# A decoder layer with two expert layers on one core: experts of the third layer chosen while the second runs

## Chip, cores, metric

One Trainium2 chip, one core. The metric is the device time of one execution in microseconds, lower is better. The same inputs are used in every run.

## The reference

Input: x, 4 x 256 tokens of 256 numbers (1024 tokens), token ids, and weights. Three layers, each added to its own input:

- x = x + A(norm(x)), where A normalises again, does causal attention with one head of 256 and adds its own input.
- x = x + E(norm(x)). The expert e of a token is given by its id (4 experts, known from the start). With the expert's matrix W (256 x 256): y = (silu(h W^T) * (h W^T)) W^T.
- x = x + M(norm(x)). The logits are h G^T with 12 columns; the two largest choose two of 12 experts, each with 160 inner numbers (w1, w3 up, w2 down), and their softmax weights mix the two results.

norm(x) takes off each token's mean and divides by the root of its variance + 1e-5; everything is float32.

## The kernel before, in words

Everything is written by hand for five engines with semaphores: PE (TensorE), DVE (VectorE), ACT (ScalarE), POOL (GpSimd) and SP (issues transfers). P = 128 tokens make a tile; NT = 8 token tiles lie on the partitions.

**First layer.** Four sequences b = 0 to 3 pass through transposes, keys, scores, softmax and `attend`. DVE adds the result to the input (x1_sb, L564), takes moments (L493 to L498), POOL computes the inverse root (`inverse_root`, L387), DVE writes the normalised rows (`normalise`, L504), and SP stores them in DRAM (h_rows, L327).

**Routing.** Tokens are sorted by expert into tiles of 128 slots. A one-hot matrix is counted by PE, DVE turns the counts into slots (`slot_ranks`, L612 to L639, then `slot_rows`, L666 to L684), PE multiplies the 0/1 matrices at_row and at_tile into a table (`slot_table`, L1160), and DVE makes of it the row numbers src and dest (`slot_tables`, L693 to L703) and the expert of each tile (`tile_experts`). For the second layer (R2: two halves of 7 tiles, 14 tiles) this is done during attention. For the third (R3: 2 x 8 columns of choices, 27 tiles) it stands between the layers.

**Expert blocks.** `expert_tensor`, `expert_vector`, `expert_scalar` and `route_by_slot` run a pipeline over the tiles i: POOL gathers 128 rows (L410), PE transposes them (L1180), DVE copies (rowsT, L715), PE does the first product, ACT silu (L1002), DVE the product with the factor (prod_sb, L732), two steps later PE transposes it (L1191, L1200), ACT copies (prodT, L992), PE does the second product, ACT copies rows_out (L1008), POOL scatters them to DRAM (y_rows, L417). Each engine works strictly in its written order. PE's order in a step i: transposes of product i-2, transposes of rows i+1, first product i, second product i-2. All products go through `product` (L1045). POOL's order: gathers 0 to 7, then one scatter and one gather in turn; a gather j waits until PE has transposed rows j-4. In the second layer ACT and DVE also split w2's rest into a high and a low part, expert by expert (L1017, L862).

**Between the layers.** When the scatters of a half have landed, SP loads the token rows y2 (L333, eight loads); DVE adds them (L798 for the first half, inside the last steps of the second layer, L805 for the second), PE transposes each token tile (L1300), ACT copies it, PE multiplies with the 12 gate columns (gate_mid, mean taken off), DVE takes the two best (`best_two`, L837 and L839), then the routing above over all 16 columns of choices at once. Meanwhile the third normalisation (DVE `late_shift` L822, ACT `third_norm` L1021) goes to DRAM (L338). `stay_warm` (L1056) issues idle bf16 matmuls. POOL's first gather of the third layer waits for the stored rows (s_h3_out) and for src (s_ready).

**End.** After the last of 27 scatters SP loads y3, DVE mixes the two choices, SP stores.

## Time and profile before

| | us |
|---|---|
| median of 3 runs | 188.78 (187.78 to 189.31) |
| the profiled execution's own time | 188.34 |
| its span in the profile | 186.6 |

All times below are microseconds from the start of the span. A row of the timeline gives an instruction's start and length; "xN" merges N of them; what stands in brackets is how long the engine idled before and who released it. Matmuls are pipelined, so the time that one takes from the next is the distance of their starts, not the length. A float32 matmul stands as two instructions. The granted PE clock is 1.00 at 2.4 GHz and 0.50 at 1.2 GHz.

### The profile page before, as it was taken

Reading aid. Unit: us, or ns where it says so; the run is one execution under the profiler, and the core shown is the slowest. Engines: PE = TensorE matmul, PEld = TensorE weight load, DVE = VectorE, ACT = ScalarE, POOL = GpSimd, SP = SyncE. Lnnn points to the kernel's source line nnn. Section 1 sums busy time; section 2 is a strip of 40 time slices with the busy share of each in tenths; the row PEclk is TensorE's granted clock in tenths of the full one; section 3 lists DMA queues with packets and bytes.
Section 4 is the critical chain, followed back from the end, with each engine's and each line's share of the span. In section 5 each row is a group of like instructions: output and inputs, shape, how many; then the busy total and the mean of one; then the engine's idle time right before and its main releaser. Section 6 shows DMA issues by size and latency. Waiting matters only on the chain.

```text
span 186.6 us, 3282 instructions
## 1 busy us (share of the span) xinstructions
PE 154.5 (83%) x880; PEld 121.4 (65%) x880; DVE 110.9 (59%) x436; ACT 69.2 (37%) x196; POOL 96.8 (52%) x117
## 2 busy tenths in 40 slices
PE   7899989976799999977699889999999988982000
PEld 5688868854688886866589557777776666661000
DVE  4555787877555667656895075665565554550264
ACT  0546736361466566523230014433433333332000
POOL 6422010165778776811143776877877778776000
PEclk9999999999999999999799999999999999999555
DMA  5899999214433337143110233323323323323595
GB/s 206 269 453 423 385 274 208 88 40 135 130 99 113 97 106 225 56 146 110 56 58 4 84 112 88 112 88 111 115 91 108 104 95 114 105 94 112 177 301 197
DMA packets 13008, 27.49 MB, mean 147 GB/s; under 512 B 2296, under 2 KB 9472, under 8 KB 12480
## 3 DMA queue, kind: packets, MB, share of 16 engines
q1 hardware_dynamic: 8320, 15.35, 24.7%
q0 software_dynamic: 3936, 10.75, 18.1%
q10 hardware_dynamic: 736, 1.19, 1.7%
q8 instruction: 8, 0.13, 0.3%
q14 instruction: 8, 0.07, 0.1%
HBM read 18.76 MB, written 8.52 MB: 146 GB/s over the span
## 4 chain that ended last, share of the span: by engine, by line
PE 49%; DMA 17%; POOL 12%; DVE 10%; issue 7%; SPq 2%; ACT 1%; DVEq 0%; POOLq 0%
PE bank L1045 32%; POOL y_rows L417 6%; POOL rows_in L410 5%; PE bank L1056 5%; DMA rows_in<-h_rows,r_src 4%; DMA y_rows<-rows_out,r_dest 4%; PE bank L1180 3%; DMA xh_sb<-y_rows 3%; DMA y_sb<-y_rows 3%; PE bank L1121 2%; PE bank L1191 2%; DMA x_sb<-in_x 1%; PE bank L1200 1%; PE bank L1082 1%; SPq L343 1%
## 5 line engine op out<-in xcount | busy, mean ns | idle before, releaser
L410 POOL DMA_INDIRECT rows_in<-h_rows,r_src x41 | 40.2, 981 | 18.3 <-issue 10.4
L417 POOL DMA_INDIRECT y_rows<-rows_out,r_dest x41 | 40.5, 987 | 14.4 <-issue 10.1
L1045 PE MATMUL bank<-w_sb,rowsT 128*128 x108 | 34.0, 437 | 0.8 <-DVE rowsT L719 0.6
L732 DVE TENSOR_TENSOR prod_sb<-silu_sb,bank 128x160 f32<-128x160 f32 (+1 forms) x41 | 14.6, 355 | 29.2 <-ACT silu_sb L1002 29.2
L1002 ACT ACTIVATE silu_sb<-bank 128x160 f32<-128x160 f32 (+1 forms) x41 | 13.5, 330 | 44.1 <-PE bank L1045 44.0
L1056 PE MATMUL bank<-warm_bf 128*128 128x256 bf16 x162 | 23.5, 303 | 1.2 <-DVE warm_bf L470 1.2
L1045 PEld LDWEIGHTS bank<-w_sb,rowsT 128*128 128x128 f32 x108 | 18.4, 190 | 5.6 <-issue 1.3
L1008 ACT ACTIVATE rows_out<-bank 128x256 f32<-128x256 f32 x41 | 15.7, 383 | 16.8 <-PE bank L1045 15.9
L1180 PE MATMUL bank<-ident,rows_in 128*128 128x128 f32 x82 | 16.4, 283 | 5.2 <-DMA rows_in<-h_rows,r_src 3.8
L715 DVE COPY rowsT<-bank 128x256 f32<-128x256 f32 x39 | 16.5, 422 | 7.1 <-PE bank L1180 6.6
L1056 PEld LDWEIGHTS bank<-warm_bf 128*128 128x128 bf16 x162 | 17.6, 110 | 4.6 <-DVE warm_bf L470 1.2
L387 POOL TENSOR_TENSOR rstd<-vareps,pow_half 128x2 f32<-128x2 f32 x8 | 5.9, 743 | 27.2 <-DVE vareps L498 16.9
L1045 PE MATMUL bank<-w2a_sb,prodT 128*128 x54 | 17.5, 406 | 0.4 <-DVE restT L726 0.4
L1180 PEld LDWEIGHTS bank<-ident,rows_in 128*128 128x128 f32 x82 | 9.5, 141 | 9.2 <-DMA rows_in<-h_rows,r_src 8.9
L1045 PE MATMUL bank<-ctx_sb,prodT 128*128 x56 | 14.6, 385 | 0.0
L1045 PE MATMUL bank<-ctx_sb,rowsT 128*128 x56 | 14.5, 381 | 0.0
L1045 PEld LDWEIGHTS bank<-w2a_sb,prodT 128*128 128x128 f32 x54 | 8.1, 188 | 8.2 <-issue 8.0
L992 ACT ACTIVATE prodT<-bank 128x128 f32<-128x128 f32 (+1 forms) x41 | 12.6, 308 | 1.2 <-PE bank L1200 1.2
L1045 PE MATMUL bank<-w2r_sb,restT 128*128 x27 | 12.7, 469 | 0.0
L1191 PE MATMUL bank<-ident,prod_sb 128*128 128x128 f32 x41 | 11.3, 275 | 1.1 <-DVE prod_sb L732 0.7
L1045 PEld LDWEIGHTS bank<-ctx_sb,prodT 128*128 128x128 f32 x56 | 9.7, 189 | 2.9 <-ACT prodT L992 0.4
L1045 PEld LDWEIGHTS bank<-ctx_sb,rowsT 128*128 128x128 f32 x56 | 9.6, 191 | 0.7
(159 smaller groups left out, 251.9 us busy)
## 6 DMA issues: line engine op xcount, KB each, us to landing
w_sb<-in_w_t SPq DMA_DIRECT2D x1, 3840.0 KB, 14.7
y_sb<-y_rows SPq DMA_DIRECT2D x8, 256.0 KB, 5.1
w2a_sb<-in_w_lo_t SPq DMA_DIRECT2D x1, 1536.0 KB, 21.8
y_sb<-in_w_hi_t SPq DMA_DIRECT2D x4, 384.0 KB, 21.9
ctx_sb<-in_ctx_t SPq DMA_DIRECT2D x1, 1024.0 KB, 6.0
h_rows<-xn_sb SPq DMA_DIRECT2D x4, 256.0 KB, 3.0
xh_sb<-y_rows SPq DMA_DIRECT2D x8, 128.0 KB, 3.2
h_rows<-h_sb SPq DMA_DIRECT2D x4, 256.0 KB, 3.0
```

Of the source, the lines that this page charges most:

```text
L387: pool.tensor_tensor(rstd[:, n, b * TB:(b + 1) * TB], vareps[:, n, b * TB:(b + 1) * TB], pow_half[:, 0, :], ALU.pow).then_inc(s_rstd[n], 1)
L410: pool.indirect_dma_start(out=rows_in[:, j % 4, :], out_offset=None, in_=blk.src[j * len(blk.src) // blk.tiles], in_offset=bass.IndirectOf ...
L417: pool.indirect_dma_start(out=blk.dst, in_=rows_out[:, j % 4, :], in_offset=None, out_offset=bass.IndirectOffsetOnAxis(ap=blk.routing.dest ...
L715: dve.tensor_copy(rowsT[:, mj % 2, :, :], bank[mj % 2][:, 0:D]).then_inc(blk.s_rowsT_sb, 1)
L732: dve.tensor_tensor(prod_sb[:, m % 2, 0:blk.width], silu_sb[:, m % 2, 0:blk.width], bank[2 + m % 2][:, factor0:factor0 + blk.width], ALU.m ...
L992: act.activation(prodT[:, m % 2, 0:n // P, :], bank[4 + m % 2][:, 0:n], ACT.Copy).then_inc(blk.s_prodT_sb, 1)
L1002: act.activation(silu_sb[:, m % 2, 0:blk.width], bank[2 + m % 2][:, 0:blk.width], ACT.Silu).then_inc(blk.s_silu, 1)
L1008: act.activation(rows_out[:, (m + 2) % 4, :], bank[6 + m % 2][:, 0:D], ACT.Copy).then_inc(blk.s_y, 1)
L1045: ins = pe.matmul(dst, a, c, start=(k == 0), stop=(k == len(lhs) - 1))
L1056: pe.matmul(dst[:, 0:S], warm_bf[:, 0:P], warm_bf[:, :], start=True, stop=True)
L1180: ins = pe.transpose(bank[m % 2][:, k * P:(k + 1) * P], cols(rows_in[:, m % 4, :], k), ident[:, :])
L1191: pe.transpose(dst[:, 0:P], src[:, 0:P], ident[:, :])
```

## The change

The 12 gate columns G are put beside the second layer's weights, so that both products of a tile deliver a part of the third layer's logits, in slot order:

- In front of each expert's W stand the gate columns: the first product of a tile (L1238 in the new file) has 268 columns instead of 256; the first 12 are h G. ACT multiplies them by the token's standard deviation, which each stored row carries as a 257th number (gate_in, L1190).
- Behind W stand W^T G, also 12 columns (second product: 268 columns). They are computed by the kernel: PE transposes the weights back (`weights_back`, 16 transposes, L1465), ACT copies them (ctx_back, 4 copies of 128 x 512), and PE multiplies in step 1 of the second layer (`gate_behind_second`, 16 products of one 128 x 128 matrix with 12 columns, 32 instructions).
- DVE adds the two parts for each of the 14 tiles and takes the two best there (`best_two`).
- The choices are turned from slot order to token order by PE (`select_by_token`) with 0/1 matrices row_at that `rows_at` transposes; DVE keeps the right column (`choices_by_token`).
- Ranks in an expert are made in two groups of 8 columns, one per half; the first group's choices, ranks and rows are done in steps 9 to 13 of the second layer, the second group's behind it. POOL builds five of the 16 at_row matrices, DVE eleven.
- A gather j of the second layer waits for gate_in of tile j-4 instead of its transposes.
- w2's rest is split in one piece instead of twelve and spread by 16 small transfers within SBUF.
- The second residual of the first half moves behind the last steps of the layer, the sums of the second half behind the choice of tiles; their loads are shared by SP and ACT (half each). The whole third normalisation is ACT's.

How the order moves. PE around step 2 of the second layer, before (L1191 and L1200 transpose the first tile's product, L1045 is the first product of tile 2):

```order
L1191 MATMUL bank<-ident,prod_sb 128x128 [waits x2_prod]
L1200 MATMUL bank<-ident,prod_sb 128x128
L1180 MATMUL bank<-ident,rows_in 128x128 [waits x2_rowsT_sb,x2_in3]
L1180 MATMUL bank<-ident,rows_in 128x128
L1045 ISA [waits x2_prod,x2_rowsT_sb]
L1045 MATMUL bank<-ctx_sb,rowsT 128x256
```

PE at the same place after the change (the same transposes are L1388, L1397 and L1371, the product is L1238):

```order
L1483 MATMUL bank<-ident_bf,r_at_row 128x128 x4
L1238 MATMUL bank<-gate_mid,h_sb 128x12 [waits s_x1,s_gate_mid,s_ctx_back_sb]
L1238 MATMUL bank<-gate_mid,h_sb 128x12 x15
L1388 MATMUL bank<-ident,prod_sb 128x128 [waits s_row_at_sb,x2_prod]
L1397 MATMUL bank<-ident,prod_sb 128x128
L1371 MATMUL bank<-ident,rows_in 128x128 [waits x2_rowsT_sb,x2_in3]
L1371 MATMUL bank<-ident,rows_in 128x128
L1238 ISA [waits s_gate_in,x2_prod,x2_rowsT_sb]
L1238 MATMUL bank<-ctx_sb,rowsT 128x268
```

The 16 gate products and the 4 of `rows_at` now stand ahead of the transposes of tile 0's product, and so of everything behind them on PE.

DVE behind the second layer, before: the sums of the second half (L805) come first, the ranks later.

```order
L805 TENSOR_TENSOR x_sb<-x_sb,xh_sb 128x256 [waits s_y2_in4]
L805 TENSOR_TENSOR x_sb<-x_sb,xh_sb 128x256 [waits s_y2_in5]
L809 BN_STATS stats<-x_sb 128x6 [waits s_x2]
L805 TENSOR_TENSOR x_sb<-x_sb,xh_sb 128x256 [waits s_y2_in6]
L809 BN_STATS stats<-x_sb 128x6 [waits s_x2]
```

DVE there after the change: the sums of the second half (L866) stand behind the ranks and the choice of tiles (L975 to L984).

```order
L942 SCALAR_TENSOR_TENSOR r_row_of<-group_tile,group_rank 128x8
L969 TENSOR_TENSOR r_start<-r_end,r_ntile 128x12
L883 SCALAR_TENSOR_TENSOR shift<-meanvar,rstd 128x2
L975 TENSOR_TENSOR group_pick<-group_hot,r_start 128x192
L979 TENSOR_REDUCE group_start<-group_pick 128x16
L981 TENSOR_TENSOR r_tile_of<-group_tile,group_start 128x16
L984 TENSOR_TENSOR r_at_tile<-iota_slot,r_tile_of 128x16x27
L866 TENSOR_TENSOR x_sb<-x_sb,xh_sb 128x256 x2
```

What feeds the third normalisation, the last thing stored before the third layer's gathers, is now at the end of DVE's queue.

The core of the diff:

```diff
+        X2 = ExpertBlock("x2", R2, [ctx_sb[:, k, :, 0:G + D] for k in range(KD)], E2, G, D,
+                         [ctx_sb[:, k, :, G:G + D + G] for k in range(KD)], h2_dram, D + 1, y2_dram)
...
+            sp.dma_start(ctx_sb[:, :, :, G:G + D], ctx_t).then_inc(s_ctx, 16)
...
+            sp.wait_ge(s_w2_low, 1)
+            for q in range(4):
+                part = w2_high if q < 2 else w2_low
+                for g in range(4):
+                    sp.dma_start(w2r_sb[q * F3R:(q + 1) * F3R, g * E3Q:(g + 1) * E3Q, :].bitcast(F32),
+                                 part[g * F3R:(g + 1) * F3R, :, :].bitcast(F32)).then_inc(s_w2r, 16)
...
+                        pool.wait_ge(s_gate_in if blk is X2 else blk.s_rowsT, j - 3)
...
+            def first_rows(cs):
+                for c in cs:
+                    pool.wait_ge(R3.s_slots, 1)
+                    pool.tensor_scalar(R3.at_row[:, c, :], iota_bf[:, :], R3.row_of[:, c:c + 1], None,
+                                       ALU.is_equal).then_inc(R3.s_rows_pool, 1)
+            first_rows(range(0, 3))
+            inverse_root(3, 0)
+            inverse_root(3, 1)
+            first_rows(range(3, ROWS_POOL))
             for b in range(BH, B):
                 inverse_root(3, b)
+            pool.wait_ge(R3.s_rows_pool, ROWS_POOL)
...
+                dve.tensor_tensor(dst[:, ts, D], vareps[:, n, ts], rstd[:, n, ts], ALU.mult).then_inc(s_norm[n], 1)
...
+                    dve.wait_ge(s_ctx, 16)
+                    dve.wait_ge(s_gate_mid, 1)
+                    for k in range(KD):
+                        dve.tensor_copy(ctx_sb[:, k, :, 0:G], gate_mid[:, k:k + 1, :].to_broadcast([P, E2, G])).then_inc(s_ctx_gate, 1)
...
+            def best_two(j):
+                dve.wait_ge(X2.s_y, j + 1)
+                dve.tensor_tensor(logit[:, j, :], bank[6 + j % 2][:, D:D + G], gate_in[:, j, :], ALU.add).then_inc(s_logit, 1)
+                dve.wait_ge(s_logit, j + 1)
+                dve.max(slot_val[:, j, :], logit[:, j, :]).then_inc(s_max8, 1)
+                dve.wait_ge(s_max8, j + 1)
+                dve.max_index(slot_idx[:, j, :], slot_val[:, j, :], logit[:, j, :]).then_inc(s_idx8, 1)
+            def choices_by_slot(g):
+                js = slice(g * NT2H, (g + 1) * NT2H)
+                dve.wait_ge(s_idx8, (g + 1) * NT2H)
+                dve.tensor_copy(choice[:, g, 0:TOPK, :].rearrange("p k j -> p j k"), slot_idx[:, js, 0:TOPK]).then_inc(s_choice, 1)
+                dve.tensor_tensor(choice[:, g, TOPK, :], slot_val[:, js, 0], slot_val[:, js, 1], ALU.subtract).then_inc(s_choice, 1)
+            def choices_by_token(g):
+                ts = slice(g * NT // HALVES, (g + 1) * NT // HALVES)
+                dve.wait_ge(s_select, g + 1)
+                for q in range(PICKS):
+                    dve.tensor_tensor(chosen_x[:, g, :, q, :], select_psum[g].rearrange("p (c q j) -> p c q j", c=NT // 2, q=PICKS)[:, :, q, :],
+                                      R2.at_tile[:, ts, 2, g * NT2H:(g + 1) * NT2H], ALU.mult).then_inc(s_picked, 1)
+                dve.wait_ge(s_picked, PICKS * (g + 1))
+                step3(dve.tensor_reduce(chosen[:, g, :, :], chosen_x[:, g, :, :, :].rearrange("p c q j -> p q c j"), AX.X, ALU.add))
...
+            def rank_group(g):
+                step3(dve.tensor_tensor(group_hot[:, g, :, :], iota_slot[:, 0:E3].rearrange("p (e o) -> p e o", o=1).to_broadcast([P, E3, CG]),
+                                        chosen[:, g, 0:TOPK, :].rearrange("p (o k) t -> p o (k t)", o=1).to_broadcast([P, E3, CG]),
+                                        ALU.is_equal))
+                join3()
+                dve.tensor_tensor_scan(flat(group_cum[:, g, :, :]), flat(group_goes_on[:, :, :]), flat(group_hot[:, g, :, :]), 0.0,
+                                       ALU.mult, ALU.add).then_inc(R3.s_onehot, 1)
+            def pick_rank(g):
+                dve.wait_ge(R3.s_counts, g + 1)
+                dve.tensor_tensor(flat(group_pick[:, g, :, :]), R3.in_rank[g], flat(group_hot[:, g, :, :]), ALU.mult).then_inc(R3.s_ranked, 1)
+                dve.wait_ge(R3.s_ranked, g + 1)
+                step3(dve.tensor_reduce(group_rank[:, g, :], group_pick[:, g, :, :].rearrange("p e c -> p c e"), AX.X, ALU.add))
...
+            def second_pick():
+                dve.wait_ge(R3.s_counts, 2)
+                step3(dve.tensor_scalar(R3.ntile_x[:, :], R3.totals, 1.0 / P, (P - 1) / (2.0 * P), ALU.mult, ALU.add))
+                pick_rank(1)
...
+            def between(i):
                 if i == 0:
                     normalise(2, h2_sb, x1_sb, B - 2)
                     moments_2(B - 1)
                 if i == 1:
                     normalise(2, h2_sb, x1_sb, B - 1)
+                if i == 13:
+                    pick_rank(0)
+                if i >= 3:
+                    best_two(i - 3)
+                if i == 11:
+                    choices_by_token(0)
...
+                if i == 1:
+                    dve.wait_ge(s_ctx_product, 1)
+                    dve.tensor_copy(ctx_sb[:, :, :, G + D:G + D + G],
+                                    bank[6][:, 384:384 + KD * E2 * G].rearrange("p (k e g) -> p k e g", k=KD, e=E2)).then_inc(s_ctx_gate, 1)
...
+                if i == 9:
+                    choices_by_slot(0)
+                if i == 11:
+                    rank_group(0)
+                if i == 12:
+                    first_carry()
+                if i == 13:
+                    first_rows()
+                if i == 14:
+                    second_residual(0)
...
+            best_two(NT2 - 1)
+            choices_by_slot(1)
+            second_residual(1)
+            choices_by_token(1)
+            rank_group(1)
+            late_shift(0)
+            rows_by_column(range(ROWS_POOL, CG))
+            second_pick()
+            late_shift(1)
+            choose_tiles()
...
+            for b in range(BH, B):
+                for t in range(b * TB, (b + 1) * TB):
+                    late_sum(t)
+                for t in range(b * TB, (b + 1) * TB):
+                    late_stats(t)
+                late_variance(b)
+                if b == BH:
+                    payload()
+                    rows_by_column(range(CG, CG + 4))
+                    late_shift(b)
+            rows_by_column(range(CG + 4, TOPK * NT))
             late_shift(B - 1)
-            tile_experts(R3, slot_tables(R3, slot_rows(R3, n)))
-            dve.tensor_tensor(gap[:, :], top_val[:, :, 0], top_val[:, :, 1], ALU.subtract).then_inc(s_gap, 1)
-            dve.wait_ge(s_gap, 1)
-            dve.tensor_tensor(gap[:, :], gap[:, :], rstd[:, 3, :], ALU.mult).then_inc(s_gap, 1)
+            choice_tables()
+            third_experts()
...
+            for e in range(E2):
+                act.wait_ge(s_ctx_back, e + 1)
+                act.activation(ctx_back[:, e, :, :, :], bank[BACK[e]][:, :], ACT.Copy).then_inc(s_ctx_back_sb, 1)
...
+                        if blk is X2:
+                            act.activation(gate_in[:, i, :], bank[2 + m % 2][:, 0:G], ACT.Copy,
+                                           scale=rows_in[:, m, D:D + 1]).then_inc(s_gate_in, 1)
+                        act.activation(silu_sb[:, m % 2, 0:blk.width], bank[2 + m % 2][:, blk.gates:blk.gates + blk.width],
+                                       ACT.Silu).then_inc(blk.s_silu, 1)
...
+            X2.scattered(act, NT2)
+            for t in range(NT // 2 + TB, NT):
+                act.dma_start(y2_sb[:, t, :], y2_rows[:, t, :]).then_inc(s_y2_late[t], 16)
...
+            def weights_back(es):
+                pe.wait_ge(s_ctx, 16)
+                for e in es:
+                    if e == E2 - 1:
+                        pe.wait_ge(R2.s_ready, 1)
+                    for o in range(KD):
+                        for i in range(KD):
+                            ins = pe.transpose(bank[BACK[e]][:, (o * KD + i) * P:(o * KD + i + 1) * P],
+                                               ctx_sb[:, i, e, G + o * P:G + (o + 1) * P], ident[:, :])
+                    ins.then_inc(s_ctx_back, 1)
+            def gate_behind_second():
+                pe.wait_ge(s_ctx_back_sb, E2)
+                pe.wait_ge(s_gate_mid, 1)
+                pe.wait_ge(s_x1, TB * B)
+                for k in range(KD):
+                    for e in range(E2):
+                        at = 384 + (k * E2 + e) * G
+                        product(bank[6][:, at:at + G], [ctx_back[:, e, o, k, :] for o in range(KD)],
+                                [gate_mid[:, o, :] for o in range(KD)], s_ctx_product if (k, e) == (KD - 1, E2 - 1) else None)
+            def rows_at(h):
+                for c in range(NT // 2):
+                    ins = pe.matmul(bank[4 + h][:, c * P:(c + 1) * P], R2.at_row[:, h * NT // 2 + c, :], ident_bf[:, :],
+                                    start=True, stop=True)
+                ins.then_inc(s_row_at, 1)
+            def select_by_token(g):
+                pe.wait_ge(s_choice, 2 * (g + 1))
+                n = PICKS * NT2H
+                for c in range(NT // 2):
+                    ins = pe.matmul(select_psum[g][:, c * n:(c + 1) * n], row_at[:, g * NT // 2 + c, :],
+                                    choice[:, g, :, :].rearrange("p q j -> p (q j)"), start=True, stop=True)
+                ins.then_inc(s_select, 1)
+            def rank_counts(g):
+                pe.wait_ge(R3.s_onehot, 1 if g == 0 else 3)
+                if g == 0:
+                    pe.wait_ge(s_const, 11)
+                rank = R3.in_rank[g]
+                hot = group_hot[:, g, :, :].rearrange("p e c -> p (e c)")
+                cum = group_cum[:, g, :, :].rearrange("p e c -> p (e c)")
+                pe.matmul(rank, upto_bf[:, :], hot, start=True, stop=False)
+                ins = pe.matmul(rank, ones_bf[:, :], cum, start=False, stop=(g == 0))
+                if g == 1:
+                    pe.matmul(rank, ones_bf[:, :], group_carry[:, :, :].rearrange("p e c -> p (e c)"), start=False, stop=True)
+                    pe.matmul(R3.totals, ones_bf[:, :], group_cum[:, 1, :, CG - 1], start=True, stop=False)
+                    ins = pe.matmul(R3.totals, ones_bf[:, :], group_cum[:, 0, :, CG - 1], start=False, stop=True)
+                ins.then_inc(R3.s_counts, 1)
+            def second_layer_extras(i):
+                if i in (0, 1):
+                    rows_at(i)
+                if i == 1:
+                    gate_behind_second()
+                if i == 10:
+                    select_by_token(0)
+                if i == 12:
+                    rank_counts(0)
...
+            weights_back(range(2, 4))
+            pe.wait_ge(s_ctx_back_sb, 3)
+            pe.wait_ge(s_ctx_gate, KD)
...
+            expert_tensor(X2, second_layer_extras)
+            pe.wait_ge(s_gate_in, NT2)
+            stay_warm(bank[2], 6)
+            select_by_token(1)
+            stay_warm(bank[2], 8)
+            rank_counts(1)
+            stay_warm(bank[2], 30)
             slot_table(R3)
-            stay_warm(bank[6], 42)
-            for s in (s_w13, s_w2a):
-                pe.wait_ge(s, 16)
-            pe.wait_ge(s_w2_low, E3)
+            stay_warm(bank[2], 20)
```

## Rows read from the trace of the kernel before

**Rows 1.** Page of the profile: the chain that ended last, shares of the span.
```profile
PE 49%; DMA 17%; POOL 12%; DVE 10%; issue 7%; SPq 2%; ACT 1%; DVEq 0%; POOLq 0%
```
**Rows 2.** Chain that ended last, in order of time: start us, length us, what.
```profile
35.72 2.15 DMA h_rows<-xn_sb
...
78.35 2.42 DMA y_rows<-rows_out,r_dest
...
81.18 3.95 DMA xh_sb<-y_rows
...
101.72 2.85 DMA rows_in<-h_rows,r_src
```
**Rows 3.** Timeline of POOL: start, length, engine, line, operation, count [idle before <-releaser].
```profile
38.77 1.20 POOL L410 DMA_INDIRECT rows_in<-h_rows,r_src  x1 [3.85 <-DMA h_rows<-xn_sb]
...
101.72 1.11 POOL L410 DMA_INDIRECT rows_in<-h_rows,r_src  x1 [2.80 <-DVE r_src L703]
...
112.63 1.00 POOL L417 DMA_INDIRECT y_rows<-rows_out,r_dest  x1 [1.01 <-ACT rows_out L1008]
...
169.39 0.96 POOL L417 DMA_INDIRECT y_rows<-rows_out,r_dest  x1 [0.53 <-ACT rows_out L1008]
```
**Rows 4.** Timeline of PE in the second layer.
```profile
46.10 0.28 PE L1191 MATMUL bank<-ident,prod_sb 128*128 128x128 f32 x1
...
47.89 1.06 PE L1045 MATMUL bank<-ctx_sb,rowsT 128*128 x4
...
52.59 1.03 PE L1045 MATMUL bank<-ctx_sb,rowsT 128*128 x4
...
63.49 1.03 PE L1045 MATMUL bank<-ctx_sb,rowsT 128*128 x4
64.36 1.04 PE L1045 MATMUL bank<-ctx_sb,prodT 128*128 x4
...
72.00 1.03 PE L1045 MATMUL bank<-ctx_sb,rowsT 128*128 x4
```
**Rows 5.** Timeline of PE between the layers: gate products, idle matmuls.
```profile
78.32 0.51 PE L1045 MATMUL bank<-gate_mid,x2T_sb 128*128 128x12 f32 x4
78.69 0.42 PE L1300 MATMUL bank<-ident,x_sb 128*128 128x128 f32 x2
...
99.70 4.75 PE L1056 MATMUL bank<-warm_bf 128*128 128x256 bf16 x42
```
**Rows 6.** Timeline of DVE from the end of the second layer on.
```profile
72.72 0.69 DVE L798 TENSOR_TENSOR x_sb<-x_sb,xh_sb 128x512 f32<-128x512 f32 x1 [0.32 <-DMA xh_sb<-y_rows]
...
74.53 0.42 DVE L732 TENSOR_TENSOR prod_sb<-silu_sb,bank 128x256 f32<-128x256 f32 x1
...
80.50 0.17 DVE L837 MAX8 top_val<-bank 128x8 f32<-128x12 f32 x1
...
80.87 0.16 DVE L837 MAX8 top_val<-bank 128x8 f32<-128x12 f32 x1
...
95.98 2.30 DVE L684 TENSOR_SCALAR r_at_row<-iota_bf,r_row_of 128x128 bf16<-128x128 bf16 x12
```
**Rows 7.** Group of DVE by form: count | busy us, mean ns of one | idle before.
```profile
L634 DVE TENSOR_TENSOR r_rank<-r_rank,r_onehot 128x192 f32<-128x192 f32 x1 | 0.4, 357 | 0.0
```
**Rows 8.** Timeline of ACT: table load, and the last normalisation of the third layer.
```profile
39.83 1.28 ACT L1002 ACT_TABLE_LOAD   x1
...
94.57 1.09 ACT L1021 ACTIVATE h_sb<-x_sb,shift,rstd 128x256 f32<-128x256 f32 x2 [4.04 <-DVE shift L822]
```
**Rows 9.** Windows: stretch, length, PE PEld DVE ACT POOL busy (x), PE clock, DMA, GB/s.
```profile
90.50:91.00 0.50, 0.49 (x3) 0.44 (x4) 0.28 (x3) 0.03 (x1) 0.10 (x1) 0.51 0.00 0
93.00:93.50 0.50, 0.50 (x4) 0.38 (x3) 0.45 (x2) 0.00 (x0) 0.00 (x0) 0.50 0.00 0
...
169.40:172.00 2.60, 0.00 (x0) 0.00 (x0) 0.00 (x0) 0.34 (x1) 1.93 (x2) 1.00 0.29 101
172.50:173.00 0.50, 0.00 (x0) 0.00 (x0) 0.00 (x0) 0.00 (x0) 0.00 (x0) 0.50 0.08 25
```

385 lines of the change are left out of this document (216 added, 169 removed).

## The prediction, made before the change was run

> **What bounds the kernel now.** I read the chain that ended last first, as a table of shares and then piece by piece in time; then the timelines of each engine where the chain leaves it, and the windows for PE's clock. PE has half of the chain [rows 1], but not evenly. In the third layer POOL sets the pace: from its first gather at 101.72 to the issue of the last but one of its 54 transfers at 169.39 it works almost without a gap, 1.29 us for each; only its first scatter waits for PE's side, 1.01 us at 112.63 [rows 3]. So what counts of everything earlier is when that first gather starts, and whether PE then delivers the first tile as fast as now (10.9 us from first gather to first scatter). The rest behind is POOL's and does not change.
>
> Up to 101.72 the chain is: PE through the second layer, the last scatter (its transfer starts with its issue at 78.35 and takes 2.42), four loads of y2 (81.18, 3.95 long), DVE's sums, then logits, ranks and table [rows 2]. That last stretch, from 85.13 to 101.72, is what the change shortens: half of the choices are ready before the layer ends, and the other half does not need y2 any more.
>
> **Part 1: the start of the second layer, +2.2 us on PE.** Before, PE has the transposes of tile 0's product at 46.10 and starts the first product of tile 2 at 47.89 [rows 4]. Now the weights are turned back first (16 transposes, and ACT's four copies, the third of which PE awaits). Most of it fills PE's waits for the first rows; I hold PE back by 0.4, to 46.5. Then come the 32 gate instructions. A row shows four of this kind, 12 columns each, from 78.32 to the next instruction at 78.69, 0.09 each [rows 5]: 2.9 us; with a little for pauses, PE is through at 49.6. Transposes 0.45, so tile 2's product starts at 50.05 instead of 47.89. ACT's table load, 1.28 [rows 8], was behind the softmax and idle; it now stands between gate_in and silu of tile 0. Silu of tile 0 then ends at about 46.9, ahead of PE's 49.6: nothing, as long as the gate products cover it. The two copies of gate columns on DVE, the constants on POOL and the factor column (four tiny instructions) lie in idle time.
>
> **Part 2: through the second layer.** From 52.59 to 72.00 tiles follow at 2.18 us (19.41 for nine, the last without its transposes, 0.22). One product of 256 columns takes 0.87 (63.49 to 64.36) [rows 4]; 268 columns make it 0.91, so a tile takes 2.265. Select in step 10 is 8 small instructions, 0.72, and the counts 0.2. Tile 13's product starts at 50.05 + 11 x 2.265 - 0.22 + 0.9 = 75.65 (before 72.00). Its product on DVE follows after the matmuls, gate_in (0.2) and silu: 77.35 to 77.75. Before, it was 74.53 and was itself held up by a residual on DVE [rows 6]. Gathers now wait for gate_in, some 1.2 us later in PE's order, so POOL's seventh goes about 3 us later; from there POOL needs 2.57 for a gather and a scatter and ends its gathers at 69; by 2.85 from issue to landing [rows 2], rows come at least 1 us before PE wants them. The last scatter goes at 80.5 instead of 78.35.
>
> **Part 3: DVE's queue behind it, 17.3 us.** From 77.75 DVE is never idle by my count. A residual with its moments takes 1.81 (72.72 to 74.53). A maximum with its index: 0.37 (80.50 to 80.87), with the added sum 0.57. A row matrix: 0.19 (12 in 2.30) [rows 6]. A form of 192 numbers takes 0.36 [rows 7], the maximum of 12 takes 0.17, so one of 96 lies between, 0.26; each that waits for the one before adds 0.03. Until the second half's choices stand by slot: first_rows 0.5, three best_two 1.7, two residuals 3.6, two conversions 0.3, which makes 83.85 (the select on PE lies beside the second residual). Then choices by token 0.65, one-hot and scan 0.65, three row matrices 0.6, second_pick 1.65, choose_tiles 1.65 and a shift, 89.15. The four last loads landed by 87. Then twice sums, moments and variance 1.87 each, payload 0.53, eight row matrices 1.5, and two shifts: 95.05.
>
> **Part 4: who is last now.** The table follows at once: matmul, three conversions, src at about 96. But the third normalisation of the last tiles starts only at 95.2 on ACT and takes 1.09 [rows 8]: 96.3. From the end of a normalisation over the store (2.15) to POOL's gather passed 3.05 in the second layer (35.72 to 38.77) [rows 2, 3]. So the first gather goes at 99.4 instead of 101.72, 2.3 us earlier. The stall on ranks goes; the stored rows are late next.
>
> **Part 5: PE's clock at the start of the third layer, +1.3 us.** Before, 42 idle matmuls filled 4.75 us until the rows came [rows 5]. Now 20 follow the table, 2.3 us from 95.3 on; the rows land at 99.4 + 2.85 = 102.25, 4.7 us after they end. PE did its last work just ahead of 169.4; its clock stood at 1.00 up to 172.0 and at 0.50 from 172.5. Behind the gate products and a pause it was at 0.51 from 90.5, and still at 0.50 up to 93.5 though PE was busy throughout [rows 9]. So I expect PE at 1.2 GHz for the first 3 to 5 us. The first two products (1.1 each) and four pairs of transposes then take double, partly while PE would have waited for rows anyway: bounds are 0 (clock stays) and 2.5, near the rows 1.3. POOL's first scatter waits for that in full. The Trainium skill (TensorE: Matmul & The Clock Gate, "HAM oscillation") warns of just this: a wait for a transfer between bursts makes the next burst start slow. By that rule the whole slow start is to be had; the rows above agree. Without it the sum would be 2.3 faster.
>
> **Sum.** -2.3 + 1.3 = -1.0: the profiled execution's 188.34 becomes 187.3. The median lies 0.44 above that execution, so I forecast 187.8 for the median. 1% is 1.9 us, about what a measurement of this kernel can tell from no change: faster by over 1% begins at 186.9, slower at 190.7.
>
> **Bounds.** Part 1: 1.5 (PE's waits take more) to 3.4 (32 x 0.11). Part 3: 15.8 to 19.3, since it sums some 75 small instructions and takes each hand-over to PE and POOL as free. The 16 small transfers within SBUF run beside gathers at 51 to 59; no row shows such, the margin of 1 us in part 2 must hold them: 0 to 0.5, taken as 0. The lighter load of w2's rest gains nothing, no one waits for it. Gathers of 257 numbers have no row; see the last rival.
>
> **Rivals.**
>
> A, the clock holds or DVE's queue is a little shorter: -2.3 or better, 186.5. For it: PE does get 20 warm matmuls and DVE's short instructions overlap in places. Against it: the rows on the clock. Chance 0.31.
>
> B, the clock also falls in the gate products of step 1, which load PE hardly (12 columns each), as it fell behind the gate products of before. Then PE is slow for some 3.4 us at the start of a layer that PE paces: +1.7, sum +0.7, 189.5. Against it: PE had next to nothing to do between 46.10 and 47.89 either, and the four instructions after it took 1.06, full speed [rows 4]. Chance 0.16.
>
> C, the slower side: DVE's queue. It now carries the choices and the sums one behind the other, and the sums, which end in the stored rows, are last. Nine hand-overs stand in it (best_two waits for ACT, choices for PE's select, counts, four roots of POOL, which builds five row matrices in between). If each costs 0.3 to 0.4, 3 us are added, sum +2.0, 190.8. It turns the forecast to slower from 1.0 us on. For it: part 3 prices all of them at nothing. Against: by my count each releaser is done before DVE comes to it. Chance 0.09.
>
> D, rows of 1028 bytes. If POOL's issue of a gather takes double for rows that are not a round size, its pair of 2.57 becomes 3.5 and POOL paces the second layer: six pairs more cost 5.8, sum +4.8, 193.6. All gathers and scatters in the rows are of 1024 bytes and take 0.96 to 1.2 [rows 3], so nothing speaks for it. The Trainium skill (DMA: Bandwidth & Descriptors, "How a descriptor splits into AXI transactions") says that a descriptor which does not start at a round address fetches an extra piece; by that the landing would take a little longer, not the issue, and the margin of 1 us holds it. Chance 0.04.
>
> **How the numbers follow.** Forecast 0.40, A 0.31, B 0.16, C 0.09, D 0.04. The forecast's own spread is 0.9 each way, so a little of it is over the line at 186.9 (0.06), and most of A (0.28). Faster 0.34, same 0.54, slower 0.12. The range takes A with a shorter queue (185.3) up to C's price (190.6).
>
> **What would show it.** Right: tile 2's first product at about 50 and tile 13's near 75.7; the last scatter near 80.5; no idle time over 0.3 on DVE from 78 to 95; POOL's first gather of the third layer released by the stored rows, at 99.4; granted clock 0.50 in the first microseconds of the third layer and some 12 us from first gather to first scatter. Wrong: the first gather released by src (then ranks still are last); a clock of 1.00 there (A); DVE idle on PE or POOL (C); gathers over 1.3 us (D); PE waiting in the second layer for rows or silu, which would say that the table load or the wait for gate_in isn't hidden.

## The result, and the profile after

| | before | forecast | after |
|---|---|---|---|
| median, us | 188.6 (187.78 to 189.31, 4 runs) | 187.8 | 195.59 (195.2 to 196.06, 4 runs) |
| the profiled execution's own time | 188.34 | 187.3 | 195.2 |
| its span | 186.6 | | 193.4 |
| first product of tile 2, second layer | 47.89 | 50.05 | 53.34 |
| first product of tile 13 | 72.00 | 75.65 | 82.13 |
| last scatter of the second layer | 78.35 | 80.5 | 88.07 |
| POOL's first gather of the third layer | 101.72 | 99.4 | 105.86 |
| its first scatter | 112.63 | 111.6 | 118.74 |
| its last scatter | 170.66 | 169.7 | 178.37 |

After to before is 1.0373, 95% interval 1.0324 to 1.0423: slower, and outside the forecast's range. Medians are over all executions and ratios leave disturbed ones out (the profiled ones of e7, c1 and f1 below are among them, so that only stretches of these are compared, and two of e8's four, so that it has no ratio); the two need not agree to the last tenth. The forecast's column for the third layer follows from part 5 and the sum.

The page of after, the shares of the chain that ended last, by engine:

```profile
PE 50%; DMA 16%; POOL 13%; DVE 9%; issue 7%; ACT 2%; SPq 1%; POOLq 0%; DVEq 0%; ACTq 0%
```

Nearly the shares of before [rows 1]; the shares don't show where 6.8 us of span came from. The timelines do. PE in the second layer, after (the columns are those of the timelines of before; L1371 are row transposes, L1388 those of a product, L1238 every product):

```profile
43.88 0.65 PE L1371 MATMUL bank<-ident,rows_in 128*128 128x128 f32 x4 [1.25 <-ACT h_sb L1169]
45.01 1.17 PE L1238 MATMUL bank<-ctx_sb,rowsT 128*128 x4 [0.48 <-DVE rowsT L778]
...
47.09 0.44 PE L1371 MATMUL bank<-ident,rows_in 128*128 128x128 f32 x2 [0.69 <-DMA rows_in<-h_rows,r_src]
...
48.50 4.11 PE L1238 MATMUL bank<-gate_mid,h_sb 128*128 128x12 f32 x32
52.45 0.45 PE L1388 MATMUL bank<-ident,prod_sb 128*128 128x128 f32 x1
...
53.34 1.99 PE L1238 MATMUL bank<-ctx_sb,rowsT 128*128 x4
...
57.76 1.40 PE L1238 MATMUL bank<-ctx_sb,rowsT 128*128 x4
...
60.34 1.07 PE L1238 MATMUL bank<-ctx_sb,rowsT 128*128 x4
...
67.08 0.44 PE L1371 MATMUL bank<-ident,rows_in 128*128 128x128 f32 x2
67.35 1.10 PE L1238 MATMUL bank<-ctx_sb,rowsT 128*128 x4
...
70.06 1.07 PE L1238 MATMUL bank<-ctx_sb,rowsT 128*128 x4
...
82.13 1.07 PE L1238 MATMUL bank<-ctx_sb,rowsT 128*128 x4
```

Against [rows 4] the reader is to see four things. The first transposes wait 1.25 for ACT's copy of the weights, and tile 0's product is at 45.01 (43.33 before). The gate products begin at 48.50 and take 4.11. The four instructions of a product take 1.99 at 53.34 instead of 1.07. And from tile 4 on the pace is 2.25 a tile, but not at tiles 7 and 8 (67.35, 70.06). The windows say why the products take double (length, then busy time of PE, PEld, DVE, ACT, POOL; granted PE clock; DMA share; GB/s):

```profile
50.00:52.00 2.00, 2.00 (x18) 2.00 (x18) 0.01 (x1) 0.33 (x1) 0.28 (x1) 0.90 0.69 208
52.00:54.00 2.00, 2.00 (x9) 1.89 (x10) 0.68 (x2) 0.38 (x1) 0.00 (x0) 0.50 0.09 33
54.00:56.00 2.00, 2.00 (x5) 1.47 (x5) 0.06 (x2) 0.55 (x2) 0.09 (x1) 0.50 0.00 0
56.00:58.00 2.00, 2.00 (x8) 1.65 (x7) 1.24 (x2) 0.77 (x2) 0.86 (x1) 0.50 0.21 41
58.00:60.00 2.00, 2.00 (x9) 1.59 (x9) 1.14 (x6) 0.55 (x2) 0.00 (x0) 0.89 0.60 152
```

PE is busy in all of it, yet its clock stands at 0.50 (1.2 GHz) from 52 to 58. POOL, after, the second layer's late gathers, its last scatter, and the third layer's first gather, first scatter and last scatter:

```profile
55.91 0.95 POOL L462 DMA_INDIRECT rows_in<-h_rows,r_src  x1 [5.63 <-ACT gate_in L1190]
60.25 0.95 POOL L462 DMA_INDIRECT rows_in<-h_rows,r_src  x1 [3.39 <-ACT gate_in L1190]
61.51 1.01 POOL L471 DMA_INDIRECT y_rows<-rows_out,r_dest  x1 [0.30 <-issue]
62.83 0.99 POOL L462 DMA_INDIRECT rows_in<-h_rows,r_src  x1 [0.30 <-issue]
...
88.07 0.97 POOL L471 DMA_INDIRECT y_rows<-rows_out,r_dest  x1 [0.31 <-issue]
...
105.86 1.11 POOL L462 DMA_INDIRECT rows_in<-h_rows,r_src  x1 [4.34 <-DMA h_rows<-h_sb]
...
118.74 1.00 POOL L471 DMA_INDIRECT y_rows<-rows_out,r_dest  x1 [2.21 <-ACT rows_out L1199]
...
178.37 0.97 POOL L471 DMA_INDIRECT y_rows<-rows_out,r_dest  x1 [0.30 <-issue]
```

Two gathers wait 5.63 and 3.39 for gate_in, a releaser that [rows 3] does not have. What released the third layer's first gather, from the chain that ended last (start, length, what):

```profile
101.75 1.10 ACT h_sb L1220 x2
102.87 2.12 DMA h_rows<-h_sb
105.12 0.74 issue
105.86 2.95 DMA rows_in<-h_rows,r_src
```

### The profile page after: what moved, and what is told of

Same layout as the page of the kernel before. It is cut to its first block, busy times and chain, and to the rows that moved or that the text cites. A ratio compares the mean times of both kernels' runs of the same rounds, so it can differ in the third digit from the quotient of the medians.

```text
span 193.4 us, 3310 instructions
## 1 busy us (share of the span) xinstructions
PE 157.2 (81%) x851; PEld 122.7 (63%) x851; DVE 113.0 (58%) x481; ACT 70.3 (36%) x199; POOL 97.0 (50%) x121
## 4 chain that ended last, share of the span: by engine, by line
PE 50%; DMA 16%; POOL 13%; DVE 9%; issue 7%; ACT 2%; SPq 1%; POOLq 0%; DVEq 0%; ACTq 0%
PE bank L1238 36%; DMA rows_in<-h_rows,r_src 10%; POOL y_rows L471 6%; POOL rows_in L462 5%; PE bank L1371 4%; PE bank L1249 3%; DMA y_sb<-y_rows 2%; PE bank L1313 2%; PE bank L1388 1%; PE bank L1274 1%; DMA h_rows<-xn_sb 1%; PE bank L1397 1%; DMA y_rows<-rows_out,r_dest 1%; POOL rstd L439 1%; DMA h_rows<-h_sb 1%
## 5 line engine op out<-in xcount | busy, mean ns | idle before, releaser
L1238 PE MATMUL bank<-w_sb,rowsT 128*128 x108 | 35.1, 449 | 0.8 <-DVE rowsT L778 0.6
L1192 ACT ACTIVATE silu_sb<-bank 128x160 f32<-128x160 f32 (+1 forms) x41 | 13.5, 329 | 39.2 <-PE bank L1238 39.2
L1371 PE MATMUL bank<-ident,rows_in 128*128 128x128 f32 x82 | 16.9, 295 | 9.6 <-DMA rows_in<-h_rows,r_src 8.4
L1238 PEld LDWEIGHTS bank<-w_sb,rowsT 128*128 128x128 f32 x108 | 18.9, 195 | 5.9 <-issue 1.8
L1249 PE MATMUL bank<-warm_bf 128*128 128x256 bf16 x104 | 16.9, 321 | 4.4 <-DVE r_at_tile L993 3.0
L1371 PEld LDWEIGHTS bank<-ident,rows_in 128*128 128x128 f32 x82 | 10.3, 149 | 13.0 <-DMA rows_in<-h_rows,r_src 11.0
L439 POOL TENSOR_TENSOR rstd<-vareps,pow_half 128x2 f32<-128x2 f32 x8 | 6.1, 766 | 24.0 <-DVE vareps L555 17.6
L1238 PE MATMUL bank<-w2a_sb,prodT 128*128 x54 | 17.5, 406 | 0.7 <-DVE restT L785 0.4
L1238 PE MATMUL bank<-ctx_sb,rowsT 128*128 x56 | 16.3, 418 | 0.5 <-DVE rowsT L778 0.5
L1249 PEld LDWEIGHTS bank<-warm_bf 128*128 128x128 bf16 x104 | 11.6, 115 | 8.0 <-DVE r_at_tile L993 3.3
L1238 PE MATMUL bank<-ctx_sb,prodT 128*128 x56 | 16.0, 413 | 0.4 <-ACT prodT L1179 0.2
L1238 PEld LDWEIGHTS bank<-w2a_sb,prodT 128*128 128x128 f32 x54 | 8.1, 188 | 8.9 <-issue 8.9
L1238 PEld LDWEIGHTS bank<-ctx_sb,prodT 128*128 128x128 f32 x56 | 11.0, 200 | 3.4 <-issue 1.3
L1238 PE MATMUL bank<-w2r_sb,restT 128*128 x27 | 12.7, 469 | 0.0
L1388 PE MATMUL bank<-ident,prod_sb 128*128 128x128 f32 x41 | 11.6, 284 | 0.5 <-DVE rest_sb L801 0.5
L1238 PEld LDWEIGHTS bank<-ctx_sb,rowsT 128*128 128x128 f32 x56 | 10.4, 208 | 1.9 <-issue 0.7
```

Source lines behind the costliest of these rows:

```text
L439: pool.tensor_tensor(rstd[:, n, b * TB:(b + 1) * TB], vareps[:, n, b * TB:(b + 1) * TB], pow_half[:, 0, :], ALU.pow).then_inc(s_rstd[n], 1)
L1192: act.activation(silu_sb[:, m % 2, 0:blk.width], bank[2 + m % 2][:, blk.gates:blk.gates + blk.width], ACT.Silu).then_inc(blk.s_silu, 1)
L1238: ins = pe.matmul(dst, a, c, start=(k == 0), stop=(k == len(lhs) - 1))
L1249: pe.matmul(dst[:, 0:S], warm_bf[:, 0:P], warm_bf[:, :], start=True, stop=True)
L1371: ins = pe.transpose(bank[m % 2][:, k * P:(k + 1) * P], cols(rows_in[:, m % 4, :], k), ident[:, :])
L1388: pe.transpose(dst[:, 0:P], src[:, 0:P], ident[:, :])
```

## The experiments

All are edits of the kernel after the change, beside 7 to 29 executions of before (medians 188.72 to 189.38). Each has one profiled execution. "Pace" is from tile 4's first product to tile 13's, "G to S" from the third layer's first gather to its first scatter, "S to S" from its first to its last scatter.

**Leaving out the new work.** The gate products go, then the weights turned back as well:

```diff
-                if i == 1:
-                    gate_behind_second()
...
-                    dve.wait_ge(s_ctx_product, 1)
-                    dve.tensor_copy(ctx_sb[:, :, :, G + D:G + D + G],
-                                    bank[6][:, 384:384 + KD * E2 * G].rearrange("p (k e g) -> p k e g", k=KD, e=E2)).then_inc(s_ctx_gate, 1)
+                    dve.memset(ctx_sb[:, :, :, G + D:G + D + G], 0.0).then_inc(s_ctx_gate, 1)
```

The second also without these:

```diff
-                    weights_back(range(0, 2))
...
-            weights_back(range(2, 4))
-            pe.wait_ge(s_ctx_back_sb, 3)
...
-            for e in range(E2):
-                act.wait_ge(s_ctx_back, e + 1)
-                act.activation(ctx_back[:, e, :, :, :], bank[BACK[e]][:, :], ACT.Copy).then_inc(s_ctx_back_sb, 1)
```

> The kernel after the change, but the 16 products of W back with the gate columns in step 1 of the second layer are left out: the 12 columns behind W are set to zero by DVE, so the second part of the logits is missing (the choices differ, the number of tiles does not). Theory 1 (PE's work in step 1 and the fall of its clock behind it cost the start of the second layer): the first product of tile 2 starts near 49.2 instead of 53.34, tile 4 near 53.8 instead of 60.34 with the clock at 1.00, the first gather of the third layer near 99.5 instead of 105.86, the time 189 to 189.5 us against 195.6. Rival (rows or gate_in hold the pipeline too, so that the time comes back later): tile 4 not earlier than 56.5, tile 13 at 79 to 80 instead of 82.13, the time 192.5 or more.

> As the run without gate products, and the 16 transposes of the weights and ACT's four copies are left out as well (nothing reads them then). Theory 1: these also delay the start of the layer, since the first rows' transposes started at 43.88, released by ACT's copy, against 41.81 before the change; so tile 0's first product starts near 43.3 instead of 45.01, and the time is another 1 to 1.7 us lower than without the products, 187.5 to 188.5. Rival (the first rows are not what the layer waits for, tile 1's rows at 47.09 are): the time stays within 0.5 of the run without products.

Both lack the second part of the logits. Measured: without products 191.36 us, ratio to before 1.0098 (1.0052 to 1.0144), tile 2 at 49.05, tile 4 at 54.19, tile 13 at 76.31, first gather at 100.02. So the products and what they do to the clock are worth 5.8 us at the third layer's first gather, as theory 1 had it to 0.5 (4.5 against r1, the unchanged kernel run again). The time came out 2 higher than expected: the third layer began slowly here too (G to S 13.75, 0.9 more than in after), and from the last scatter to the end it took 18.22 where after took 16.83. That last stretch differs from 16.8 to 18.2 among all the kernels here. Without the weights turned back: 190.46 us, tile 0's product at 43.87 instead of 44.78, but PE now waits for rows, and tile 13 is at 76.65:

```profile
42.37 0.44 PE L1366 MATMUL bank<-ident,rows_in 128*128 128x128 f32 x2 [0.83 <-DMA rows_in<-h_rows,r_src]
43.60 0.44 PE L1366 MATMUL bank<-ident,rows_in 128*128 128x128 f32 x2 [0.79 <-DMA rows_in<-h_rows,r_src]
...
46.06 0.44 PE L1366 MATMUL bank<-ident,rows_in 128*128 128x128 f32 x2 [0.89 <-DMA rows_in<-h_rows,r_src]
...
48.27 0.44 PE L1366 MATMUL bank<-ident,rows_in 128*128 128x128 f32 x2 [0.28 <-DMA rows_in<-h_rows,r_src]
```

The copies cost 0.9 at the first tile, and a late gather took that back in this execution. (The rows at 47.09 are tile 2's, not tile 1's as the expectation says.) The 0.9 between the medians is the size of the spread.

**Why the clock falls.** Idle matmuls between the gate products (two ahead of each of the eight groups in e3, one in f1, two and d2's edit in f2):

```diff
                         at = 384 + (k * E2 + e) * G
+                        stay_warm(bank[6], 2)
```

The products in step 0 (d1):

```diff
                 if i in (0, 1):
                     rows_at(i)
-                if i == 1:
+                if i == 0:
                     gate_behind_second()
```

Idle matmuls in the two pauses ahead of the products (d2):

```diff
+            stay_warm(bank[3], 10)
             pe.wait_ge(s_ctx_back_sb, 3)
...
+                    if blk is X2 and known == 1:
+                        stay_warm(bank[3], 8)
                     if known is None or (known != late and known < blk.tiles - 1):
```

> The kernel after the change with two idle bf16 matmuls of 256 columns ahead of each of the eight gate product groups, 16 in all, some 1.8 us of work that gives nothing. Theory 1 (the clock falls because the gate products load PE hardly, and its fall costs 3.0 us in tiles 2 and 3): the clock stays at 1.00 from 50 to 59, the gate block takes 5.9 instead of 4.1, tile 2 starts its first product near 54.7 (53.34 without), tile 4 near 59.2 (60.34 without), the time is 194.5, 1.1 lower. Rival (the clock falls whatever stands there, or its fall costs nothing since tiles 2 and 3 wait for others): tile 4 at 62, the time 197.4.

> The kernel after the change, unchanged, beside the next three. In the runs of single edits so far the clock fell in step 1 of the second layer in some executions (first product of tile 4 at 60.3) and held in others (55.7 to 56.5), with the same code there. Theory 1 (the fall is a matter of chance around PE's pauses there, and the kernel's time depends on it): this kernel's times spread over 191 to 196 us, each execution near one of two values about 3 apart, and the median comes out below 195.6. Rival (in this kernel it always falls, as in four of four executions so far judged by their mean clock): 195.2 to 196.1 again.

> The kernel after the change with one edit: the 16 gate products at the end of step 0, ahead of the transposes of tile 2's rows. In the profiled executions so far the clock fell where the products began at 48.37 or later (five of five) and held where they began at 47.2 to 48.0 (three of three). Theory 1 (late rows of tile 2 open a pause ahead of the thin products, and the two together make the clock fall): products begin at 46.1, the clock is 1.00 through 50 to 58, tile 2's first product at 51.5, tile 4's near 57, the time 2.5 to 3.5 below the unchanged kernel's 195.8. Rival (the products alone make it fall, and what let it hold elsewhere was chance): the clock at 0.50 from 52, the time within 1 of 195.8.

> The kernel after the change with idle matmuls in two pauses of PE and nothing else: ten ahead of the wait for the third copy of the weights (1.25 of pause, 1.1 of matmuls), eight ahead of the transposes of tile 2's rows (0.7 to 1.0 of pause, 0.9 of matmuls). No needed work is moved. Theory 1: the clock holds through 50 to 58 though the products still begin at 48.5, tile 4 near 57.2 instead of 60.3, the time 2.5 to 3 below 195.8. Rival (the pauses have no part in it): the clock at 0.50 from 52, the time as the unchanged kernel's or up to 0.5 higher.

> The kernel after the change with one idle matmul ahead of each of the eight pairs of gate products, 0.9 us. The pauses ahead of the products were shown not to matter (filled, the clock fell all the same). Theory 1 (the thin products themselves make it fall): the clock holds through 50 to 58 in the profiled execution, tile 4's first product near 57.6 instead of 60.3, the time 2 below the unchanged kernel's 195.8. Rival (it falls by chance whatever PE runs there; in the two kernels with idle work between the products it held by luck): the clock at 0.50 in 52 to 56, the time 195.8 to 196.7.

> The kernel after the change with idle matmuls in both pauses and two ahead of each pair of gate products (16, 1.8 us): PE has dense work from 42 on. Theory 1: the clock holds, tile 4 near 58.5, the time 1 to 1.5 below 195.8. Rival: as for the run with one between, 196.5 or more.

| kernel | median (lowest to highest) | ratio to before (95%) | clock behind the products | tile 2 | tile 4 |
|---|---|---|---|---|---|
| after | 195.59 (195.2 to 196.06) | 1.0373 (1.0324 to 1.0423) | 0.50 | 53.34 | 60.34 |
| r1, unchanged again | 195.82 (193.06 to 196.83) | 1.0336 (1.0239 to 1.0434) | 0.50 | 52.58 | 58.76 |
| e3, 2 between | 193.5 (192.9 to 195.72) | 1.0239 (1.0153 to 1.0324) | 1.00 | 54.24 | 58.73 |
| d1, products in step 0 | 194.09 (192.82 to 195.65) | 1.0269 (1.0211 to 1.0326) | 0.50 | 53.88 | 59.09 |
| d2, pauses filled | 194.02 (193.02 to 195.15) | 1.0272 (1.0222 to 1.0323) | 0.50 | 52.36 | 58.29 |
| f1, 1 between | 193.5 (191.49 to 196.88) | 1.0263 (1.0195 to 1.0331) | 0.50 | 54.87 | 60.84 |
| f2, pauses filled and 2 between | 194.03 (193.93 to 194.91) | 1.034 (1.0291 to 1.0388) | 1.00 | 53.40 | 57.90 |

My theory when I wrote the expectations of d1 and d2, that the pause for tile 2's rows decides, fell. In d1 the products begin at 45.92, ahead of the pause for tile 2's rows, and the clock falls within them; in d2 both pauses are full, and it falls behind them. Windows of d1, then of d2:

```profile
46.00:48.00 2.00, 2.00 (x21) 2.00 (x20) 0.74 (x5) 1.97 (x4) 1.04 (x2) 1.00 0.41 144
48.00:50.00 2.00, 2.00 (x14) 2.00 (x13) 0.32 (x1) 0.35 (x1) 0.69 (x1) 0.62 0.23 66
50.00:52.00 2.00, 2.00 (x8) 1.78 (x8) 0.94 (x4) 0.00 (x0) 0.00 (x0) 0.50 0.00 0
```

```profile
46.00:48.00 2.00, 2.00 (x18) 1.70 (x16) 0.75 (x5) 1.97 (x4) 1.08 (x2) 1.00 0.45 154
...
50.00:52.00 2.00, 2.00 (x20) 2.00 (x20) 0.17 (x1) 0.00 (x0) 0.00 (x0) 0.96 0.63 197
52.00:54.00 2.00, 2.00 (x7) 1.67 (x6) 0.51 (x2) 0.38 (x1) 0.00 (x0) 0.50 0.00 0
```

Both medians lie 1.7 to 1.8 below r1's, between what the two theories had; the intervals of their ratios overlap r1's. The clock can also fall ahead of the products: in e3 it was at 0.50 from 46 to 48 and in f1 from 48 to 50, behind PE's waits (1.26 for the copy of the weights and 0.48 for rowsT in e3; the same two and 1.22 for rows in f1). So f1's expectation says too much where it has the pauses shown not to matter; filling them did not stop the fall in d2. f1 shows both falls in one execution, and with it its theory 1, that one idle matmul ahead of each group keeps the clock up, fell:

```profile
48.00:50.00 2.00, 2.00 (x9) 1.37 (x8) 1.43 (x5) 0.73 (x3) 0.76 (x1) 0.50 0.20 60
...
52.00:54.00 2.00, 2.00 (x24) 2.00 (x23) 0.00 (x0) 0.00 (x0) 0.00 (x0) 1.00 0.30 64
54.00:56.00 2.00, 2.00 (x11) 1.78 (x11) 0.68 (x2) 0.38 (x1) 0.00 (x0) 0.61 0.00 0
```

Of the kernels in the table only f2, with dense work from 42 on, had 1.00 throughout, and its six executions lie within 1 us of each other where those of the others in the table spread over 2.1 us or more (but the first four of after over 0.9). Its block with the idle matmuls took 4.65 us to the next instruction against 3.55 in r1, so they cost 1.1 and not the 1.8 of the expectation, and its tile 4 still comes 0.9 to 2.4 earlier than in r1 and after. In time the filling pays for itself and no more: the ratio is r1's. Its windows:

```profile
50.00:52.00 2.00, 2.00 (x23) 1.95 (x23) 0.00 (x0) 0.15 (x1) 0.10 (x1) 1.00 0.68 200
...
54.00:56.00 2.00, 2.00 (x13) 1.70 (x12) 0.94 (x3) 1.13 (x4) 0.95 (x1) 1.00 0.00 0
```

Chance has a part. Of 12 profiled executions with nothing between the products (after, r1, e4 to e8, c1, c2, d1 to d3) the clock fell in or behind them in eight and held in four (e4, e5, e8, c2). The Trainium skill (TensorE: Matmul & The Clock Gate, "What's actually happening") calls the number of slow matmuls at a kernel's start run-variable; if the same holds for a fall in its middle, the same code may go either way, and these twelve agree. The same code did: e5, e6 and e8 differ from after only behind this place, and the clock held in e5 and e8 and fell in after, r1 and e6. Two windows of e5, to be read against those of after:

```profile
50.00:52.00 2.00, 2.00 (x17) 1.89 (x17) 0.68 (x2) 0.38 (x1) 0.00 (x0) 1.00 0.64 197
52.00:54.00 2.00, 2.00 (x13) 1.70 (x12) 1.07 (x2) 1.20 (x4) 0.96 (x1) 1.00 0.00 0
```

Where it held, tile 2 to tile 4 took 4.49; where it fell, 5.38 to 7.00 (c2 and d1, whose products stand elsewhere, left out). Chance may not be the whole of it. Of the ten of these executions with the products in step 1, the three in which the clock held are the three in which the products began first (47.23 to 47.96); in the other seven they began at 48.10 or later. With the products in step 0 it held in c2 (begun at 46.13) and fell in d1 (45.92). What goes with the early start is not shown.

r1's times spread from 193.1 to 196.8, as its theory 1 had it in part, but its median is no lower than after's.

**Late rows.** e4 lets gathers wait for a copy of the 257th number instead of gate_in (ACT reads the copy); e7 moves the 16 small transfers.

```diff
+                        dve.tensor_copy(std_sb[:, j:j + 1], rows_in[:, mj % 4, D:D + 1]).then_inc(s_std, 1)
-                        pool.wait_ge(s_gate_in if blk is X2 else blk.s_rowsT, j - 3)
+                        pool.wait_ge(s_std if blk is X2 else blk.s_rowsT, j - 3)
```

In e7 the wait and the loops move:

```diff
-            sp.wait_ge(s_w2_low, 1)
-            for q in range(4):
...
             X2.scattered(sp, NT2H)
             for b in range(BH):
                 sp.dma_start(y2_sb[:, b * TB:(b + 1) * TB, :], y2_rows[:, b * TB:(b + 1) * TB, :]).then_inc(s_y2_in[b], 16)
+            sp.wait_ge(s_w2_low, 1)
+            for q in range(4):
...
             X2.scattered(sp, NT2)
```

> The kernel after the change, but DVE copies each row's 257th number away behind its rowsT copy (14 copies of one column), ACT's gate_in reads the copy, and gather j waits for that copy of tile j-4 and not for gate_in. Theory 1 (the late gathers are hidden behind PE): POOL's gathers 6 and 7 go 2 to 4 us earlier, tile 13's first product moves by less than 0.5, the time within 0.5 of 195.6. Rival (the wait for gate_in costs, rows of tiles 7 to 9 come late to PE): tile 13 a microsecond or more earlier, the time 194.6 or lower.

> The kernel after the change with the 16 small transfers of w2's rest moved behind the loads of the first half, out of the stretch 57 to 68 in which the gathers of the second layer run. Theory 1 (they only take turns with gathers that have time to spare): nothing, within 0.5 of 195.6. Rival (they make gathers land late: gather 8 took 4.2 us from 62.83): the landings in that stretch fall to about 2.9, tiles 7 and 8 follow at 2.25 and not at 2.5 and 2.7, tile 13's first product and the time 0.7 lower, 194.9.

Medians: e4 192.22 (ratio 1.0205, 1.0113 to 1.0296), e7 192.93 (1.0218, 1.0067 to 1.0368). Most of e4's gain is the clock, which held in its profiled execution (tile 4 at 55.82); it held in e5 and e8 too, without this edit, so I don't count it as the edit's. (e4 and the five edits together also merge two semaphores of the first layer, to make room for the new one.) What the edits themselves do is told by the pace from tile 4 to 13:

| | after | r1 | e1 | e5 | e8 | f2 | e4 | e7 | c1 |
|---|---|---|---|---|---|---|---|---|---|
| pace, us | 21.79 | 22.00 | 22.12 | 21.79 | 21.96 | 22.00 | 21.05 | 21.00 | 21.06 |

In the kernels left out, those with neither edit have 22.01 to 22.39 (e2 23.35), those with both 20.98 to 21.34. Either edit gives 0.7 to 1.0, and both together no more: gathers that wait for gate_in have no time to spare, and beside the small transfers they land late (gather 8 of after, issued at 62.83, was there for PE's transposes at 67.08). Of the gathers issued from 57 to 70 the median one took 3.5 us to land in after and 3.8 in r1, 4.1 in e4, and 2.8 in e7 and c1, where the small transfers are elsewhere. Both rivals were right in kind, against theory 1.

**The third layer.** e5 adds idle matmuls, e8 takes the source rows behind the addition for unused slots:

```diff
             slot_table(R3)
-            stay_warm(bank[2], 20)
+            stay_warm(bank[2], 56)
```

```diff
-                dve.tensor_scalar(R3.src[:, :], R3.dest[:, :], R3.rows - 1, None, ALU.bitwise_and).then_inc(R3.s_ready, 1)
...
                 dve.tensor_tensor(R3.dest[:, :], R3.dest[:, :], R3.unused[:, :], ALU.add).then_inc(R3.s_ready, 1)
+                dve.wait_ge(R3.s_ready, 1)
+                dve.tensor_scalar(R3.src[:, :], R3.dest[:, :], R3.rows - 1, None, ALU.bitwise_and).then_inc(R3.s_ready, 1)
```

> The kernel after the change with 56 idle matmuls behind the table instead of 20, some 4 us more, so that PE is busy until the first rows of the third layer are there. Theory 1 (the slow clock at the start of the third layer costs its first scatter 2 us: 12.88 from first gather to first scatter against 10.91 before the change): the clock is 1.00 through 109 to 114, first gather to first scatter 11.0 to 11.3, the time 2 lower, 193.6. Rival (the rest of the third layer waits for POOL and rows in any case, so that a later first scatter is hidden): the first scatter moves, the last does not, the time 195.3 or more.

> The kernel after the change with the source rows taken behind the addition for unused slots, as before the change, so that unused slots of the third layer read different rows of the source; after the change all of them read row 0. Theory 1 (1408 of 3456 slots are unused, the last tiles wholly, and 128 reads of one row land later: the last gather took 3.96 us to PE's transposes against 2.71 before the change, and the last scatters wait for it): the last gather lands in 2.7 to 3.0, first to last scatter issue 58.0 to 58.4 instead of 59.63, minus some 0.3 for the longer way to src (hidden, since stored rows are last), the time 1.2 to 1.6 lower, 194.2. Rival (the late rows come from elsewhere, the order of slots or queues): 59.5 again, the time within 0.5 of 195.6.

> The kernel after the change with DVE's last four row matrices behind the last shift instead of four before it: shift(3) no longer has row matrices 12 to 15 ahead of it, and POOL's roots are covered by matrices 8 to 11. Theory 1 (the stored rows are last, and they hang on DVE's queue): the last shift comes 0.6 us earlier than 101.55 relative to the end of the second layer, and so does the first gather, still released by the stored rows; the time 0.6 lower, 195.0. Rival (the table becomes last, or DVE waits for POOL's root instead): the first gather moves less than 0.3.

e5: median 191.7 (1.0183, 0.9998 to 1.0368), its clock in the second layer held too, so the median is not the edit's alone. Windows of after at the third layer's first products, then of e5:

```profile
109.00:110.00 1.00, 0.40 (x3) 0.16 (x2) 0.42 (x1) 0.00 (x0) 0.69 (x2) 0.82 0.36 115
110.00:111.00 1.00, 1.00 (x2) 0.73 (x3) 0.00 (x0) 0.00 (x0) 0.73 (x1) 0.50 0.42 131
...
112.00:113.00 1.00, 1.00 (x5) 0.66 (x3) 0.14 (x1) 0.30 (x1) 0.00 (x0) 0.50 0.09 33
```

```profile
104.00:105.00 1.00, 0.44 (x2) 0.20 (x2) 0.30 (x1) 0.00 (x0) 0.87 (x1) 1.00 0.42 127
...
106.00:107.00 1.00, 1.00 (x7) 0.57 (x5) 0.14 (x1) 0.31 (x1) 0.69 (x2) 1.00 0.31 78
```

G to S is 11.69, and 11.41 to 12.24 in the four later kernels with the 56, mean of the five 11.9. In the twelve with 20 whose first product took 2.50, after among them, it is 12.75 to 14.08, mean 13.5 (that product took 1.34 in the five). e6 alone had 20 and a full clock there (11.40), which is chance again. So the slow clock costs 1.6 of an excess of 2.6 over before's 10.91: theory 1 in its cause, but 1 us of the excess is something else.

e8: median 192.58 (190.86 to 195.75), and its clock in the second layer held. S to S:

| | before | after | r1 | e1 to e7, d1, d2, f1, f2 | e8 | c1, c2, c3, d3 |
|---|---|---|---|---|---|---|
| us | 58.03 | 59.63 | 59.67 | 59.26 to 59.87 | 58.42 | 58.44, 58.12, 58.24, 58.39 |

Every kernel with spread source rows is 0.8 to 1.75 faster here than every one without (theory 1). By the reference's choices 21 of the 27 tiles hold tokens, so the last six gathers of after read one row 128 times. The last of them took 3.96 until PE had its rows (166.32 to 170.28); it took 2.88 in e8 and 2.71 before. The same stretch is 3.72 to 4.10 in all thirteen kernels without spread source rows, and 2.71 to 2.88 in all six with them. In e8 POOL issues its last scatters with one wait for rows_out of 0.89, where after had 0.66, 0.88 and 1.20:

```profile
115.72 1.00 POOL L471 DMA_INDIRECT y_rows<-rows_out,r_dest  x1 [2.34 <-ACT rows_out L1198]
...
171.00 0.97 POOL L471 DMA_INDIRECT y_rows<-rows_out,r_dest  x1 [0.30 <-issue]
172.86 0.97 POOL L471 DMA_INDIRECT y_rows<-rows_out,r_dest  x1 [0.89 <-ACT rows_out L1198]
174.14 0.97 POOL L471 DMA_INDIRECT y_rows<-rows_out,r_dest  x1 [0.30 <-issue]
```

e6 puts the last four row matrices behind the last shift instead of four ahead of it:

```diff
+                if b == B - 1:
+                    late_shift(BH)
                 late_variance(b)
                 if b == BH:
                     payload()
-                    rows_by_column(range(CG, CG + 4))
-                    late_shift(b)
-            rows_by_column(range(CG + 4, TOPK * NT))
+            rows_by_column(range(CG, CG + 4))
             late_shift(B - 1)
+            rows_by_column(range(CG + 4, TOPK * NT))
```

Median 194.19 (1.0348, 1.0175 to 1.052). From the second layer's last scatter to the third's first gather: 17.79 after, 17.80 in r1, 17.77 to 17.79 in e1, e5 and e8, 16.98 in e6. The 0.6 expected is 0.8.

**All together.** c1 has the five edits e4 to e8, d3 also d2's idle matmuls, c2 the products in step 0, c3 those with one idle matmul ahead of each pair.

> The kernel after the change with five edits at once: the copy of the 257th number, 56 idle matmuls behind the table, the last four row matrices behind the last shift, the small transfers late, the spread source rows. By theory 1 they add up where they touch different waits: 0.75 (gathers and small transfers, one gain between them), 2 (slow start of the third layer), 0.6 (shift), 1.2 (last gathers): 4.5 less than the unchanged kernel beside it, about 189.5 with a mixed clock in step 1. Rival (edits hide each other, POOL has other work then): a gain of 3 or less.

> As the kernel with five edits, and the 16 gate products stand at the end of step 0, ahead of the transposes of tile 2's rows, so that the wait for these rows (0.5 to 1.0 in the traces so far) is filled by the products. Theory 1 (that pause ahead of the thin products takes part in the fall of the clock): tile 2's first product 0.7 to 1 earlier and the clock at 1.00 through 50 to 58 in every execution, the time 1 to 2 lower than with five edits, 188. Rival (the thin products alone make it fall): the clock falls from about 51 on all the same, gain 0.7 or less.

> As the kernel before it, with one idle matmul of 256 columns ahead of each of the eight pairs of gate products, 0.9 us of work that gives nothing. If the clock already holds without them, the time is 0.9 higher than without; if it falls without them and holds with them, 2 lower.

> The five edits together (copy of the 257th number, 56 idle matmuls, last row matrices late, small transfers late, spread source rows) and the idle matmuls in the two pauses. If the clock then holds in every execution, the slow half of the times with five edits alone (189.9 to 192.9) goes: the median 188, at or just under the kernel before. Rival: the spread has another cause, 189.5 to 190 again.

| | median (lowest to highest) | ratio to before (95%) |
|---|---|---|
| c1 | 189.92 (187.1 to 193.67) | 0.9992 (0.9939 to 1.0044) |
| c2 | 189.95 (188.33 to 194.17) | 1.0079 (1.0026 to 1.0131) |
| c3 | 190.23 (187.67 to 194.77) | 1.0043 (0.9977 to 1.0108) |
| d3 | 189.62 (187.47 to 191.94) | 0.9979 (0.9932 to 1.0026) |

The five edits give 5.9 against r1 on the same chip and bring the kernel level with before, which had 189.38 (187.24 to 192.78) beside c1. None beats it measurably, and c2 lies 0.3 to 1.3% above it; where the products stand made no difference that these runs can tell. d3 spreads over 4.5 us and c1 over 6.6, but before itself over 5.5 beside them, so the spread is not the second layer's clock alone.

## Why the prediction was wrong

**The step that failed is part 1**, "the start of the second layer, +2.2 us on PE". It measured +5.45 at tile 2, and +7.75 at tile 4 (60.34 against 52.59), after which the pace was near the forecast. Forecast and execution differ by 5.76 at tile 4 (50.05 + 2 x 2.265 = 54.58), and the rows split this:

- The gate products began at 48.50, not 46.5: 2.0. I let PE be held back by 0.4, for the weights turned back. These did hold the first transposes back (0.9 by e2 against e1), but what PE waited for last was tile 2's rows. It transposed them at 47.09, 2.13 later than before:

```profile
44.96 0.44 PE L1180 MATMUL bank<-ident,rows_in 128*128 128x128 f32 x2 [0.60 <-DMA rows_in<-h_rows,r_src]
```

  Their gather was issued at 42.80 (42.21 before) and PE had them 4.29 later instead of 2.75 (3.33 in e2, 4.96 in f1); why is open. The second `rows_at` took another 0.23 (48.27 to 48.50) that was in no term. In e4 and e5, where PE did not wait for these rows, the products began at 47.31 and 47.23, 0.8 and 0.7 behind the forecast.
- The block took 3.95 to the next transposes instead of 3.1: 0.85. At full clock it takes 3.55 (r1, 48.56 to 52.11), 0.111 an instruction, so 0.45 of this is work and 0.4 the clock. My row had four with 0.09 [rows 5]; between idle matmuls groups of four take 0.37 again (e3, 49.33 to 49.70), so four were too short a sample for 32 in a row. The Trainium skill (TensorE: Matmul & The Clock Gate, "LDWEIGHTS (loading the stationary operand)") puts the load of the stationary operand at its columns divided by 1.2, in ns. For 128 columns that makes 107 ns, and 3.4 us for 32, an estimate from that page; it is nearer to the trace than my 2.9.
- The slow clock, which part 1 put at nothing: 0.44 in the transposes, 7.00 instead of 4.53 from tile 2 to tile 4, 2.9 in all, and the 0.4 within the products, so 3.3.

So rival B was the case, beside late rows and a block priced too low. I had priced it at +1.7, for 3.4 us of slow clock, with a chance of 0.16; the clock was at 0.50 from 52 to 58 and partly on either side. I held against it that four instructions behind an idle PE took 1.06 in [rows 4]. That evidence was right and beside the point: 3.7 us of products of 12 columns are not like a short pause. [rows 9] had shown a slow clock behind such products, and part 5 used it while part 1 did not.

**Part 2** was right in its pace (2.265 forecast, 2.245 measured) and near in select and counts (0.72 and 0.2 forecast, 0.84 and 0.20 measured), and wrong in "rows come at least 1 us before PE wants them": 0.7 more at tile 13, the late gathers. It named the wait for gate_in and the small transfers, and priced both at nothing.

**Part 3**, DVE's queue of 17.3, was right: from 84.15 to the end of the last shift at 101.71 it is 17.6, and the only idle time in it is 0.16:

```profile
83.81 0.42 DVE L791 TENSOR_TENSOR prod_sb<-silu_sb,bank 128x256 f32<-128x256 f32 x1 [0.41 <-ACT silu_sb L1192]
...
101.55 0.16 DVE L883 SCALAR_TENSOR_TENSOR shift<-meanvar,rstd 128x2 f32<-128x2 f32 x1 [0.16 <-POOL rstd L439]
```

C fell with it, and so did D: POOL's gathers take 0.95 to 0.99 in the rows above.

**Part 4** was right: the stored rows release the first gather, and the stretch from the last scatter to it fell from 23.37 to 17.79 (forecast 18.9). Counted from tile 13's first product, the forecast was 23.75 and the measured 23.73, so the 1.1 between 18.9 and 17.79 is a last scatter forecast too early by that. The change does shorten what it was to shorten, by 5.6. The second layer gave back 9.7 of last scatter (78.35 to 88.07), hence +4.1.

**Part 5** had the mechanism, and A fell: the clock was at 0.50 there. But +1.3 was too little: 12.88 less 10.91 is +2.0 here, and up to 3.2 elsewhere (r1), beyond the bound of 2.5. With the clock full e5 still keeps 0.8.

**Missed altogether:** the third layer's last gathers, +1.6 (59.63 against 58.03), of which e8 gives back 1.2. The diff moved one line, the source rows ahead of the addition for unused slots, and I read it as an earlier src. The prediction had "The rest behind is POOL's and does not change".

The sum: 6.46 at the first gather, 0.7 to the first scatter, 1.6 to the last, and 0.85 less behind it (16.83 to the execution's end against 17.68; no effect of the change, as r1 has 17.61) make 7.9, the distance from 187.3 to 195.2.

Open stays what decides in one execution that the clock holds behind the same code, why tile 2's rows came late, what the rest of the slow start (0.5 to 1.3 with the clock full) consists of, and whether a form of the gate products without 32 loads of weights would make the change pay. That was not tried.

## What to carry over

Work that is "free" because PE waits anyway is not free if it is thin: ask of every block of narrow products what the clock does behind it, and look for such a block in the trace before costing it by its busy time. When a gather's release is moved later, even by a microsecond, count the slack of the whole chain of gathers and scatters, not of one. And when the order of two small index operations changes, ask what the unused entries now point to.

## What the hardware showed that I had not expected

- A PE busy in 2.00 of 2.00 us with products of 12 columns had its clock halved within or behind them, in eight of twelve executions without idle work between them. With 16 idle matmuls of 256 columns between them and the pauses filled it was at full speed in the one execution profiled, and tile 4 came 0.9 to 2.4 earlier though the block took 1.1 longer (4.65 against 3.55).
- An instruction of these products takes 0.111 us in a row of 32 (3.55) and 0.09 in a group of four between idle matmuls (0.37).
- 128 reads of one and the same 1 KB row land later than 128 reads of different rows: 3.96 against 2.88 us from issue to PE at the third layer's last gather, and 3.72 to 4.10 against 2.71 to 2.88 over nineteen kernels.
- 16 small transfers within SBUF beside a chain of gathers cost that chain 0.8 us (21.79 to 21.00); the median gather took 3.5 us to land beside them and 2.8 without.
